# A two-layer image kernel written anew as an unrolled program: 2x2 sums stored and multiplied in the layer, row-scan sums and gates through DRAM

## The chip, the cores and the metric

The kernel runs on one core of one Trainium2 chip. The metric is device time in microseconds. TensorE's granted clock has two levels in this trace, full and half; PEclk gives their mean over a stretch as a share of full.

## What is computed

Layer 0 projects 256 channels to 16, filters each 256x256 plane in the frequency domain, projects back and adds the input. Layer 1 normalises the result, averages 2x2, projects to 128 values and 128 gates, convolves, runs a gated recurrence along rows and columns, both ways each, gates, projects, upsamples and adds.

```python
xp = jnp.einsum('bchw,mc->bmhw', x, w_in)              # x: (4, 256, 256, 256) float32, 16 channels m
fs = jnp.fft.fftshift(jnp.fft.fft2(xp, norm='ortho'), axes=(-2, -1))
...
x = x + jnp.einsum('bmhw,cm->bchw', x_enh, w_out)       # end of layer 0
...
y = y.reshape(B, C, h, DS, w, DS).mean(axis=(3, 5))     # 2x2 means, h = w = 128
y = jnp.einsum('oc,bchw->bohw', w_in, y)
y, gate = (y[:, :INNER], y[:, INNER:])                  # INNER = 128
y = jax.nn.silu(lax.conv_general_dilated(y, w_dw, ...)) # depthwise 3x3
s = (1.0 - d) * state + d * v                           # d = sigmoid(wd y + bd), v = wv y + bv
y = 0.5 * (rows + cols) * jax.nn.sigmoid(gate)          # scans along rows and along columns, both ways
y = jax.image.resize(einsum(w_out, y), (B, C, H, W), method='bilinear')
return residual + y
```

## The kernel before

Four images follow each other in hardware loops (`Fori`). Every engine has its program written by hand, in its own block, and semaphores order them. Five stages per image, with a meeting of all engines (`leave`) between them:

- **Project.** The input is read in 64 chunks of 1 MB (256 channels x 1024 pixels, rows of 4 KB) into eight slots of `SX`. Two chunks make a step p, 32 steps. Per step TensorE projects to 32 channels in four column groups (L518), ScalarE squares (L700) and copies out (L704) and stores 256 KB to `proj_d` from its own DMA queue (L706). VectorE sums 2x2 (L967, L972), TensorE multiplies the sums by `wpool` (L529), VectorE copies one product into `Y` (L978) and the other into one of two buffers `gstage` (L981). SyncE stores that as 256 KB of `gate_d` (L359); the copy two steps later waits for the store (`gate_out`). The store to `proj_d` is written `m (k n) -> k m n` with k = 4: four blocks of 32 rows.
- **Fourier.** Per channel forward1 (L548), forward2 (L557), inverse1 (L566), inverse2 (L575), eight matmul instructions each, with a ScalarE copy between them; each of the four has its own pair of PSUM banks. VectorE shapes the spectrum in four groups of four channels between all forwards and the inverses (L1006 to L1063). GpSimd splits the result into three bfloat16 parts (L844 to L847), which SyncE stores to `xs_d`.
- **Statistics.** Eight chunks, each a load from `xe_d` and one from `proj_d` of 512 KB, into four pairs of buffers. They are written `m (g n) -> g m n` with g = 8. TensorE multiplies by `gram` (L603), VectorE adds up.
- **Layer.** First the part of layer 0 is added into `Y`: 32 matmuls with `cmix` (L612), 32 adds (L1134), 32 normalising passes (L779). Then a row phase of 32 blocks of four rows: four taps of the convolution on TensorE (L634), five on VectorE (L1164), Silu (L795), two matmuls for the recurrence (L621, L622), three ScalarE passes (L786 to L789), a product (L1140) and two scans (L1143, L1145) on VectorE, the sum of the scans on GpSimd (L865). Then a column phase of 32 blocks with gates, scans and sums only, and last the gate phase of 32 blocks (L612, L1192, L812, L1185).
- **Out.** 32 steps of two chunks. VectorE upsamples (L1211 to L1218), TensorE multiplies by `wup` (float32, L668) and adds a bfloat16 product of six stacked parts (L669), VectorE adds to x (L1231), ScalarE's queue stores (L822). Per step DMA moves 2 MB in, 2 MB out and 384 KB of stacks, loaded as 48, 32 and 16 rows of 4 KB (L458 to L460).

A float32 matmul is two MATMUL instructions. SyncE issues every load.

Of the kernel before, what the change touches and what calls it, by code (L numbers as in the profile page):

```python
# [22 lines left out]
U16 = mybir.dt.uint16  # L23
# [20 lines left out]
YROWS = LOW + 3  # L44
# [60 lines left out]
def columns():  # L105

    c = np.zeros((P, 26), np.float32)
# [8 lines left out]
    c[:, 24] = 0.5  # L116
    c[:, 25] = 1
    c[0, 8:12] = 1
    for band in range(8):
        c[:, 16 + band] = part == band  # L120
    return c


def build(nc, B, x, out, t):
    ctx = ExitStack()
    with ctx:
# [33 lines left out]
        cmix = sb("cmix", [P, 8, SIDE])  # L160
        wscan = sb("wscan", [P, 4, P])
        wup = sb("wup", [P, SIDE])
        wstack = sb("wstack", [6 * CM, SIDE], BF16)
        gram = sb("gram", [P, P])
        ones = sb("ones", [P, P])
        taps = sb("taps", [P, 4, P])
        cols = sb("cols", [P, 26])
        vec = sb("vec", [P, 32])
        sums = sb("sums", [P, 224])
        stat = sb("stat", [P, 16])  # L170
        bank = ctx.enter_context(nc.psum_tensor("bank", [P, 8, 512], F32))

        kappa, negk, half_h, quart_h = (cols[:, i:i + 1] for i in range(4))
        gnw, gnb = vec[:, 0:2], vec[:, 2:4]
        bd, bv, hbd = [vec[:, 4:5], vec[:, 6:7]], [vec[:, 5:6], vec[:, 7:8]], [vec[:, 8:9], vec[:, 9:10]]
        half, one = cols[:, 24:25], cols[:, 25:26]
# [3 lines left out]
        sum_x, sum_xx, cross, sum_xe = sums[:, 0:64], sums[:, 64:128], sums[:, 128:136], sums[:, 136:144]  # L180
        rs, cshift = stat[:, 8:9], stat[:, 9:11]
        TE_TAPS = [0, 1, 2, 3]
        VE_TAPS = [4, 5, 6, 7, 8]


        def sv(a, n):
            return S[:, a:a + n]


        basis = [sv(5120 + q * 1024, 1024)[0:GK, :].bitcast(U16).rearrange("p (k n) -> p k n", k=16) for q in range(2)]  # L190
        basis16 = [sv(5120 + q * 1024, 1024)[0:GK, :].bitcast(BF16).rearrange("p (k n) -> p k n", k=16) for q in range(2)]
        wgain = [sv(784 + 8 * j, 8)[0:GK, :].bitcast(BF16) for j in range(3)]

        vert = [sv(q * 1024, 1024) for q in range(2)]
        pooled = [sv(2048 + q * 1024, 1024).rearrange("p (h n) -> p h n", h=2) for q in range(2)]
        pstage = [sv(4096 + q * 512, 512) for q in range(2)]
        gstage = [sv(5120 + q * 512, 512) for q in range(2)]
        junk = sv(6144, 1024).bitcast(BF16)

        freq = S[:, 0:8192].rearrange("p (m n) -> p m n", m=CM)  # L200
        img = [sv(8192 + m * 512, 512).rearrange("p (t n) -> p t n", t=2) for m in range(8)]
# [1080 lines left out]
```

## Time and profile before

| | us |
|---|---|
| median of 2 runs (5320.94 to 5340.64) | 5330.79 |
| the profiled execution | 5352.78 |
| its span | 5350.7 |

| | busy us | share |
|---|---|---|
| PE | 3986.6 | 75% |
| PE weight loads | 1740.8 | 33% |
| DVE | 3876.5 | 72% |
| ACT | 1701.4 | 32% |
| POOL | 825.4 | 15% |

DMA moved 1068.35 MB, 200 GB/s over the span; HBM read 685.25 MB and written 381.69 MB. The mean granted clock was 0.892. A share is a mean over five stages with different limits; what matters is how much each engine, and DMA, is busy within a stage. The first image starts at 98.5 us, the others at 1404, 2722 and 4030 us.

### The profile page before, as it was taken

The numbers are of one execution on the slowest core, as the hardware profiler recorded it, in microseconds if no ns is written. First come the engines' busy times: TensorE is split into PE (matmuls) and PEld (weight loads), VectorE is DVE, ScalarE is ACT, GpSimd is POOL, SyncE is SP. The second block draws the span as 40 slices with busy tenths as digits, with TensorE's granted clock in tenths as the row PEclk, the third lists the DMA queues.
The fourth block names the chain that finished last, engine by engine and source line by source line (L and its number), as shares of the span: only waits on it lengthen the run. The fifth ranks groups of instructions, "written<-read, shape, count | busy, mean of one in ns | idle before, by whom it ended". The sixth has DMA issues, their size and how long they took to land.

```text
span 5350.7 us, 53080 instructions
## 1 busy us (share of the span) xinstructions
PE 3986.6 (75%) x11732; PEld 1740.8 (33%) x11732; DVE 3876.5 (72%) x4784; ACT 1701.4 (32%) x2301; POOL 825.4 (15%) x612
## 2 busy tenths in 40 slices
PE   4786785788778587578877858758887785865887
PEld 2245231233225333123322633213332262321333
DVE  3555799877665579977766648997775664999776
ACT  3643334300354243420045414441005532444100
POOL 0004014300000411520000221251000022125100
PEclk9897897899899699789989979978998987997999
DMA  7853100599983400079998330008998823001999
GB/s 217 309 208 102 47 0 0 194 409 411 366 314 141 131 11 0 0 266 409 408 350 314 112 119 0 0 12 329 406 403 338 298 84 108 0 0 31 356 406 374
DMA packets 373489, 1068.35 MB, mean 200 GB/s; under 512 B 32422, under 2 KB 116358, under 8 KB 368254
## 3 DMA queue, kind: packets, MB, share of 16 engines
q1 hardware_dynamic: 286846, 765.04, 39.5%
q10 hardware_dynamic: 86528, 302.01, 14.0%
q8 instruction: 43, 0.70, 0.1%
q14 instruction: 72, 0.59, 0.0%
HBM read 685.25 MB, written 381.69 MB: 199 GB/s over the span
## 4 chain that ended last, share of the span: by engine, by line
DMA 35%; PE 25%; DVE 21%; issue 13%; SPq 2%; DVEq 2%; ACT 2%; POOL 1%; ACTq 0%; POOLq 0%
DMA gate_d<-SX 14%; DMA SX<-xs_d 12%; PE bank L668 10%; DVE SX L1145 7%; DMA SX<-proj_d 3%; DVE SX L1140 3%; DVE SX L1164 3%; PE bank L612 3%; PE bank L669 3%; PE bank L548 2%; DVE SX L1143 2%; PE bank L557 2%; DMA SX<-in_x 2%; DMA SX<-pe_d 1%; PE bank L634 1%
## 5 line engine op out<-in xcount | busy, mean ns | idle before, releaser
L668 PE MATMUL bank<-SX,wup 128*128 128x512 f32 x2048 | 1129.7, 634 | 259.2 <-DMA SX<-xs_d 220.3
L1231 DVE TENSOR_TENSOR SX<-SX,bank 128x1024 f32<-128x1024 f32 x512 | 618.7, 1219 | 387.9 <-PE bank L669 387.6
L668 PEld LDWEIGHTS bank<-SX,wup 128*128 128x128 f32 x2048 | 404.3, 202 | 700.4 <-issue 564.2
L621 PE MATMUL bank<-SX,wscan 128*128 (+1 forms) x512 | 337.5, 746 | 320.3 <-DVE SX L1140 285.4
L700 ACT ACTIVATE SX<-SX 128x2048 bf16<-128x2048 f32 x256 | 489.1, 1910 | 262.8 <-DMA SX<-in_x 227.1
L518 PE MATMUL bank<-SX,wproj 128*32 128x512 f32 x2048 | 311.3, 735 | 287.1 <-DMA SX<-in_x 230.5
L634 PE MATMUL bank<-Y,taps 128*128 (+1 forms) x1024 | 455.6, 597 | 86.0 <-DVE SX L1164 86.0
L529 PE MATMUL bank<-SX,wpool 128*128 128x512 f32 x1024 | 498.3, 632 | 0.0
L844 POOL TENSOR_TENSOR SX<-SX 128x512 f32<-128x512 f32 x64 | 82.2, 1285 | 2629.9 <-ACT SX L733 2629.9
L1143 DVE TENSOR_TENSOR_SCAN SX<-SX 128x516 f32<-128x516 f32 x256 | 432.2, 1688 | 31.2
L700 ACT ACT_TABLE_LOAD x32 | 41.1, 1283 | 1212.8 <-issue 1138.2
L669 PE MATMUL bank<-SX,wstack 96*128 96x512 bf16 x1024 | 407.3, 398 | 0.0
L1145 DVE TENSOR_TENSOR_SCAN SX<-SX 128x516 f32<-128x516 f32 x256 | 390.8, 1527 | 0.0
L786 ACT ACTIVATE SX<-bank,vec 128x512 f32<-128x512 f32 x256 | 175.7, 686 | 590.9 <-DVE SX L1145 442.0
L1164 DVE SCALAR_TENSOR_TENSOR SX<-Y,vec,SX 128x512 f32<-128x512 f32 x512 | 347.9, 747 | 0.0
L612 PE MATMUL bank<-SX,cmix 128*128 128x512 f32 x512 | 284.1, 670 | 84.3 <-DMA SX<-pe_d 60.8
L967 DVE TENSOR_TENSOR SX<-SX 128x1024 f32<-128x1024 f32 x256 | 311.9, 1218 | 23.0 <-issue 23.0
L622 PE MATMUL bank<-SX,wscan 128*128 (+1 forms) x512 | 320.2, 713 | 0.0
L529 PEld LDWEIGHTS bank<-SX,wpool 128*128 128x128 f32 x1024 | 196.8, 203 | 337.0 <-issue 336.1
L634 PEld LDWEIGHTS bank<-Y,taps 128*128 128x128 f32 x1024 | 189.1, 189 | 351.2 <-issue 351.2
L865 POOL TENSOR_TENSOR Y<-SX 128x512 f32 (+1 forms) x128 | 163.4, 1276 | 860.7 <-DVE SX L1145 860.7
L621 PEld LDWEIGHTS bank<-SX,wscan 128*128 128x128 f32 x512 | 93.7, 216 | 554.5 <-issue 553.4
(169 smaller groups left out, 5130.1 us busy)
## 6 DMA issues: line engine op xcount, KB each, us to landing
SX<-in_x SPq DMA_DIRECT2D x512, 1024.0 KB, 18.8
out<-SX ACTq DMA_DIRECT2D x256, 1024.0 KB, 10.0
proj_d<-SX ACTq DMA_DIRECT2D x128, 256.0 KB
gate_d<-SX SPq DMA_DIRECT2D x128, 256.0 KB, 15.7
SX<-gate_d SPq DMA_DIRECT2D x32, 1024.0 KB, 4.6
xs_d<-SX SPq DMA_DIRECT2D x192, 128.0 KB, 1.9
SX<-xs_d SPq DMA_DIRECT2D x128, 192.0 KB, 8.5
SX<-proj_d SPq DMA_DIRECT2D x64, 256.0 KB, 3.5
```

Source lines behind the costliest of these rows:

```text
L529: last = mm(bank[:, 2 + 2 * o + q, :], wpool[:, h, o * P:(o + 1) * P], pooled[q][:, h, :], start=h == 0, stop=h == 1)
L612: mm(bank[:, 6 + n % 2, :], cmix[:, n // 4, half * P:(half + 1) * P], pe_t[:, (n % 4) * 512:(n % 4 + 1) * 512], start=True, stop=True).the ...
L621: mm(bank[:, 2 + q, :], wscan[:, 2 * w, :], rhs, start=True, stop=True)
L622: mm(bank[:, 4 + q, :], wscan[:, 2 * w + 1, :], rhs, start=True, stop=True).then_inc(s["z_ps"], 1)
L634: last = mm(bank[:, q, :], taps[:, k, :], rhs, start=k == 0, stop=k == len(TE_TAPS) - 1)
L668: mm(bank[:, 2 * k + j, :], wup[:, h * P:(h + 1) * P], up[q][:, px], start=True, stop=False)
L669: last = mm(bank[:, 2 * k + j, :], wstack[:, h * P:(h + 1) * P], stack[q][:, px], start=False, stop=True)
L700: A(junk, xslot[c].rearrange("p h n -> p (h n)"), ACT.Square, accum_out=sum_xx[:, bass.ds(8 * i + c, 1)]).then_inc(s["square_done"], 1)
L1143: v.tensor_tensor_scan(out=fsc[q][:, 0:SCAN], data0=keep[q][:, 0:SCAN], data1=take[q][:, 0:SCAN], initial=0.0, op0=ALU.mult, op1=ALU.add)
L1145: v.tensor_tensor_scan(out=bsc[q][:, 1:SCAN + 1][:, ::-1], data0=keep[q][:, 1:SCAN + 1][:, ::-1], data1=take[q][:, 1:SCAN + 1][:, ::-1], i ...
L1164: stt(conv[q].rearrange("p (r w) -> p r w", w=LOW), src, dw[:, tap:tap + 1], acc, ALU.mult, ALU.add)\
L1231: tt(xv, xv, bank[:, 2 * k:2 * k + 2, :].rearrange("p k n -> p (k n)"), ALU.add).then_inc(s["added"], 1)
```

## The change

The program is written anew, with every loop unrolled in Python; slots follow the number of the chunk. A list of stages orders the work: A (project), B (Fourier), D (statistics and layer), E (out), then A and B of the next image. The functions could lay A or B beside D or E, but the order calls none of that (`other` is None), and all engines meet after each stage.

- **A.** Ring of six 1 MB slots. The 2x2 sums are stored, 512 KB per step, to `pool_d`, in place of the products with `wpool` and of the 256 KB to `gate_d`. The projection and its store to `proj_d` stay.
- **B.** One bank for fwd1 and inv1, one for fwd2 and inv2; forward of channel c and inverse of channel c - 3 take turns; VectorE shapes groups of two channels. The result is stored once, in float32. No GpSimd.
- **D.** Statistics with two pairs of buffers and a second float32 matmul (`twice`) in place of a VectorE pass. The 2x2 sums of xe are split into bfloat16 parts and stored six times 512 KB to `ps_d` (`m (g n) -> g m n`, g = 8). The layer is 71 steps: block j's product with `wpool` and `wpe` and normalising at step j, convolution at j + 2 (five taps TensorE, four VectorE), Silu at j + 3, recurrence at j + 4, scans at j + 5, sum (on VectorE) at j + 6; row sums go to `sum_d`. From step 36 the 32 column blocks, each with the gate half of the product, a tanh, a scaling and a store to `gate_d`.
- **E.** x is read and written by halves of the channels, rows of 8 KB. GpSimd adds `sum_d` and multiplies by `gate_d`, both loaded again (256 KB each per step). The part of layer 0 is a float32 matmul of 32 rows in each of four row groups (`wxe`), on `xe_c`, loaded from `xe_d` in four pieces per two steps.

```diff
-YROWS = LOW + 3
+YROWS = LOW + 9
...
+def DA_ORDER(b, nxt):
+
+    return [("D", b, None)]
+
+
+def EB_ORDER(b, nxt):
+
+    return [("E", b, None)] + ([("A", nxt, None), ("B", nxt, None)] if nxt else [])
+
+
+SLOTS = 6
+ROWSTEPS, STEPS = 36, 71
+PIECES = 76
+TE_TAPS = [0, 1, 2, 3, 8]
+VE_TAPS = [4, 5, 6, 7]
...
+def piece(k):
+
+    t, back = divmod(k, 2)
+    c = t // 2 - 3 * back
+    return ("fwd1 fwd2 inv1 inv2".split()[2 * back + t % 2], c) if 0 <= c < CM else (None, c)
...
+                else:
+                    sp.wait_ge(s["pool_done"], 64 * b + a + 1)
+                    sp.dma_start(pool_d[b, p], pooled[p % 2].rearrange("p h n -> p (h n)")).then_inc(s[f"pool_out{p % 2}"], 16)
+                    load_upto(use_of["A", b, a] + SLOTS - 2)
...
+                        px = xe_d[b, :, g * 4096:(g + 1) * 4096].rearrange("m (j k n) -> k j m n", j=2, k=4)
+                        for r in range(4):
+                            sp.dma_start(xe_c[g % 2][32 * r:32 * r + 32, :], px[r]).then_inc(s[f"xe_in{g % 2}"], 16)
...
+                    def low(j, o, dst):
+                        for h in range(2):
+                            mm(dst, wpool[:, h, o * P:(o + 1) * P], pl[j % 2][:, h, :], start=h == 0, stop=False)
+                        px = slice(j % 4 * 512, j % 4 * 512 + 512)
+                        mm(dst, wpe[:, o * P:(o + 1) * P], st[j // 4 % 2][:, px], start=False, stop=True).then_inc(s["low_ps"], 1)
...
+                        for r in range(4):
+                            g32 = slice(32 * r, 32 * r + 32)
+                            last = mm(bank[:, 2 * pair[r // 2] + r % 2, :], wxe[g32, p % 2, h * P:(h + 1) * P], xe_c[p // 2 % 2][g32, :],
+                                      start=False, stop=True)
...
+                            A(rst[q], bank[:, q, :], ACT.Tanh, scale=hrs, bias=hcs).then_inc(s["gtanh_done"], 1)
+                            act.wait_ge(s["gtanh_done"], n + 1)
+                            A(rst[q], rst[q], ACT.Identity, scale=0.5, bias=half).then_inc(s["g_st"], 1)
+                            act.wait_ge(s["g_st"], n + 1)
+                            act.dma_start(gate_d[b, j], rst[q]).then_inc(s[f"gate_out{q}"], 16)
```

Out on SyncE's queue, before: one turn's two steps. `SX<-in_x` is a pair of 1 MB chunks, `SX<-xs_d` the stacks.

```order
335 L453 DMA SX<-in_x 128x2x1024 x2
336 L455 REGISTER_ALU
337 L458 DMA SX<-xs_d 48x2048
338 L459 DMA SX<-xs_d 32x2048
339 L460 DMA SX<-xs_d 16x2048
340 L453 DMA SX<-in_x 128x2x1024 x2
```

And in the change, stage E, two steps:

```order
210 L502 DMA Z<-xe_d 32x1x512 x4
211 L495 DMA Z<-sum_d 128x512
212 L495 DMA Z<-gate_d 128x512
213 L377 DMA ring<-in_x 128x2048 x2
214 L495 DMA Z<-sum_d 128x512
215 L495 DMA Z<-gate_d 128x512
216 L377 DMA ring<-in_x 128x2048 x2
```

Three wide stack loads per step have become, per two steps, four loads of 32 partitions each from `xe_d` and four of 128 partitions.

TensorE in the row phase, before (a loop's turn holds two blocks of this kind; `taps` is the convolution, `wscan` the recurrence, and 0 to 3 loop instructions stand between):

```order
228 L634 MATMUL bank<-Y,taps 128x512
229 L639 ISA
230 L619 ISA
231 L621 ISA
232 L621 MATMUL bank<-SX,wscan 128x512
233 L622 MATMUL bank<-SX,wscan 128x512
```

And one step of the change between steps 4 and 31:

```order
114 L655 MATMUL bank<-Y,wscan 128x512
115 L658 MATMUL bank<-Y,wscan 128x512
116 L672 MATMUL bank<-Y,taps 128x512 x5
117 L637 MATMUL bank<-Z,wpool 128x512 x2
118 L639 MATMUL bank<-Z,wpe 128x512
```

Six float32 matmuls per block (four taps, two of the recurrence) have become nine and one in bfloat16; the 32 `cmix` matmuls ahead of the row phase and the 32 behind the column phase are gone.

## Rows read from the trace of the kernel before

**Rows 1.** Busy time by stage of the second image; the first line names the columns.

```profile
core 0: us, PE busy (x) PEld busy (x) DVE busy (x) ACT busy (x) POOL busy (x), PEclk, DMA share, GB/s
1397.00:1668.00 271.00, 200.99 (x769) 67.81 (x770) 160.63 (x256) 156.25 (x168) 0.00 (x0) 0.89 0.81 306
1668.00:1820.00 152.00, 123.03 (x512) 104.91 (x511) 93.55 (x156) 59.36 (x109) 63.42 (x48) 0.87 0.28 86
1820.00:1888.00 68.00, 27.81 (x34) 8.89 (x34) 29.38 (x65) 1.49 (x2) 0.31 (x1) 0.58 0.45 137
1888.00:1922.00 34.00, 33.37 (x65) 10.41 (x66) 21.33 (x31) 24.43 (x30) 0.98 (x8) 0.96 0.04 15
1922.00:2303.00 381.00, 264.59 (x513) 99.88 (x511) 360.94 (x369) 153.53 (x228) 121.76 (x80) 0.88 0.03 6
2303.00:2355.00 52.00, 42.30 (x72) 12.79 (x73) 39.33 (x61) 26.04 (x32) 20.02 (x16) 0.86 0.73 261
2355.00:2712.00 357.00, 298.46 (x759) 124.29 (x758) 258.39 (x247) 0.00 (x0) 0.00 (x0) 0.94 1.01 400
```

**Rows 2.** Chain of work that ended last, project stage: start us, us, what.

```profile
1426.72 16.20 DMA gate_d<-SX
...
1613.71 14.52 DMA gate_d<-SX
```

**Rows 3.** Busy time by stretch, columns as in rows 1: stretches of DMA.

```profile
1641.00:1647.00 6.00, 2.58 (x17) 0.65 (x16) 2.06 (x5) 4.01 (x4) 0.00 (x0) 0.85 0.26 105
1822.00:1850.00 28.00, 9.78 (x11) 3.52 (x12) 7.51 (x13) 0.00 (x0) 0.00 (x0) 0.56 0.54 135
1858.00:1873.00 15.00, 10.21 (x13) 3.02 (x12) 9.81 (x16) 0.00 (x0) 0.00 (x0) 0.59 0.51 209
2400.00:2700.00 300.00, 246.66 (x631) 102.14 (x629) 219.99 (x210) 0.00 (x0) 0.00 (x0) 0.95 1.02 405
```

**Rows 4.** DMA issues, whole run: names, engine, count, size, us to landing.

```profile
SX<-in_x SPq DMA_DIRECT2D x512, 1024.0 KB, 18.8
proj_d<-SX ACTq DMA_DIRECT2D x128, 256.0 KB
gate_d<-SX SPq DMA_DIRECT2D x128, 256.0 KB, 15.7
```

**Rows 5.** Timeline, project stage, TensorE: start us, us, engine, line, what.

```profile
1652.27 1.92 PE L518 MATMUL bank<-SX,wproj 128*32 128x512 f32 x16 [0.39 <-DMA SX<-in_x]
```

**Rows 6.** Timeline, Fourier stage: one direction of one channel, and a copy.

```profile
1677.03 1.89 PE L557 MATMUL bank<-fwd,SX 128*128 128x256 f32 x8
1677.23 0.60 ACT L717 ACTIVATE SX<-bank 128x512 f32<-128x512 f32 x1 [1.13 <-PE bank L548]
1678.75 1.89 PE L548 MATMUL bank<-fwd,SX 128*128 128x256 f32 x8
```

**Rows 7.** Timeline, statistics: one chunk's two float32 matmuls.

```profile
1838.88 3.77 PE L603 MATMUL bank<-SX,gram 128*128 128x512 f32 x4 [4.50 <-DMA SX<-proj_d]
```

**Rows 8.** Timeline, row phase of the first image.

```profile
705.16 7.13 PE L634 MATMUL bank<-Y,taps 128*128 x16 [1.62 <-DVE SX L1164]
705.57 5.45 DVE L1164 SCALAR_TENSOR_TENSOR SX<-Y,vec,SX 128x512 f32<-128x512 f32 x8
...
711.80 1.23 DVE L1143 TENSOR_TENSOR_SCAN SX<-SX 128x516 f32<-128x516 f32 x1
712.95 1.21 DVE L1145 TENSOR_TENSOR_SCAN SX<-SX 128x516 f32<-128x516 f32 x1
```

**Rows 9.** Groups by line, row phase: names, count, busy us, mean ns, idle before.

```profile
L1140 DVE SCALAR_TENSOR_TENSOR SX<-bank,vec,SX 128x512 f32<-128x512 f32 x31 | 22.7, 733 | 0.0
L786 ACT ACTIVATE SX<-bank,vec 128x512 f32<-128x512 f32 x31 | 21.3, 686 | 64.1 <-DVE SX L1145 53.5 <-PE bank L622 10.6
```

**Rows 10.** Chain of work that ended last, out stage.

```profile
2404.53 0.22 PE bank L669
2404.75 0.86 PE bank L668 x2
```

More of the change, by code:

```diff
@@ L192, in build @@
[L192 to L201, printed above, removed]
@@ new lines, in build @@
+        rg_in0 rg_in1 pl_gate y_fin xe_in0 xe_in1 up_rows up_ready up_ps added"""
+        s = {n: ctx.enter_context(nc.semaphore(n)) for n in names.split()}
+        order = stages(B)
+        uses, use_of = [], {}
+        for kind, b, other in order:
+            owner = ("E", b) if kind == "E" else ("A", b) if kind == "A" else ("A", other)
+            if kind in "AE" or (kind == "D" and other is not None):
+                for i in range(64):
+                    use_of[owner + (i,)] = len(uses)
+                    uses.append(owner + (i,))
@@ L606, in _ @@
-                mm(bank[:, 4, 0:2], ones[:, :], stat[:, 0:2], start=True, stop=True).then_inc(s["tot_ps"], 1)
-                leave(pe, "end_stats", b)
-                def correct(n, half, added, product):
-                    pe.wait_ge(s[added], freed(b * 32 + n))
-                    mm(bank[:, 6 + n % 2, :], cmix[:, n // 4, half * P:(half + 1) * P], pe_t[:, (n % 4) * 512:(n % 4 + 1) * 512],
-                       start=True, stop=True).then_inc(s[product], 1)
-                for n in range(32):
-                    correct(n, 0, "corr_add", "corr_ps")
@@ L829, in _ @@
+            for q in range(SLOTS):
+                act.wait_ge(s[f"x_out{q}"], 16 * max([m for u, m in enumerate(stored) if u % SLOTS == q]))
         @block.gpsimd
@@ L920, in _ @@
+            ts(twice[:, :], yv(640, 128), 2.0, None, ALU.mult)
             ts(wup[:, :], wup[:, :], 1.0 / 128, None, ALU.mult)
[L922 to L927 removed]
@@ L948, in _ @@
-            st.wait()
-            st.done(ts(gains[:, :, 0:2 * P], gains[:, :, 0:2 * P], quart_h, half_h, ALU.mult, ALU.add))
+            for j in range(2):
+                ts(wxe[:, j, :], yv(256, 256), cols[:, 16 + j:17 + j], None, ALU.mult)
             dve.wait_ge(s["te_setup"], 1)
@@ new lines, in _ @@
+            tt(gram[:, :], yv(512, 128), bank[:, 4, 0:P], ALU.mult)
+            R = 6 * CM
+            w32, p16, acc = bank[0:R, 5, 0:SIDE], [yv(3840 + 128 * j, 128)[0:R, :].bitcast(BF16) for j in range(3)], yv(4224, 256)[0:R, :]
+            r1 = yv(4480, 256)[0:R, :]
+            su.done(v.tensor_copy(p16[0], w32)); su.wait()
+            su.done(tt(r1, w32, p16[0], ALU.subtract)); su.wait()
+            su.done(v.tensor_copy(p16[1], r1)); su.wait()
+            su.done(tt(r1, r1, p16[1], ALU.subtract)); su.wait()
@@ new lines, in _ @@
+            su.done(ts(gains[0:1, :, P:2 * P], gains[0:1, :, P:2 * P], 0.5, None, ALU.mult)); su.wait()
+            for j in (1, 3):
+                su.done(tt(corner[:, :, j], extra[:, :, j // 2], extra[:, :, GA1B - GA1 + j // 2], ALU.add)); su.wait()
+                su.done(ts(corner[:, :, j], corner[:, :, j], 0.25, 1.0, ALU.mult, ALU.add))
+            for j, slot in ((0, 0), (2, P)):
+                su.done(ts(corner[:, :, j], gains[:, :, slot], 0.5, 1.0, ALU.mult, ALU.add))
+            su.wait()
```

1673 lines of the change are left out of this document (820 added, 853 removed).

## The prediction

> **What bounds the kernel now.** I cut the second image into its stages with the busy times by stretch [rows 1]; their sum, 1315 us, is a quarter of the span but for the 98 us of setup. The reader is to see that each stage has another limit. In the out stage DMA's share is 1.01: pure transfer. In the row and column phases DMA is idle and VectorE is busy 361 of 381 us. The Fourier stage hands one plane from TensorE to ScalarE and back. The project stage is the odd one: DMA's share is 0.81, and no engine is busy more than 201 of 271 us.
>
> The chain of waits explains it [rows 2]: twelve waits for `gate_d` stores from 1426.72 to 1613.71, one per two steps, so (1613.71 - 1426.72)/11/2 = 8.50 us a step. The stretches of DMA say why [rows 3]. With all engines at work they move 405 GB/s, 25.3 GB/s each. While only the tail of `proj_d` stores and what shares its engines is under way (1641 to 1647) the share is 0.26 and the rate 105 GB/s: four of sixteen engines. In the statistics, whose loads have g = 8 outermost, it is 0.51 and 209 GB/s: eight. The number of engines follows the outermost dimension of the DRAM side. Take them to be the same ones each time. Then the four of `proj_d` carry per step, by the sizes of [rows 4], 2 x 1024/16 KB of x (2 x 2.59 us), 256/16 KB of gates (0.65) and 256/4 KB of projections (2.59): 8.42 us against the 8.50 seen, while the other twelve carry 5.83. So four engines bound the project stage.
>
> The Trainium skill says this as a rule (DMA: Bandwidth & Descriptors, section "Why a DMA increments its semaphore by 16 and not by 1"): a copy runs on the largest number up to 16 that divides the slowest dimension of both sides, on the lowest-numbered engines. By that rule the `xe_c` loads below would sit on engines 0 and 1; the trace agrees for 4 and 8.
>
> **Stage A.** 512 KB of sums per step take the place of 256 KB of gates: 1.30 for 0.65 us on each engine. The four busy ones now need 5.18 + 1.30 + 2.59 = 9.07 us, 32 steps 290 us, against 32 x 8.42 = 270 for a stage of 271. The look-ahead of four chunks is enough: loads for a step are issued when the sums of the previous one are done, some 5 us before the queue would run dry. TensorE keeps the projection alone, 1.92 us per step in four column groups [rows 5], VectorE the sums (161 us now, copies among them). Four x loads of stage E are issued in A's tail, 4 x 2.59 = 10 us. A becomes 301: **+30**.
>
> **Stage B.** Eight matmul instructions need 1.89 us with the filling, 1.73 from start to start (1677.03 to 1678.75), the copy 0.60 [rows 6], and from the end of one to the start of the next over a copy I count 0.67. Forward and inverse share a bank, so a channel costs 1.89 + 0.67 + 1.73 + 1.89 + 0.67 + 1.73 = 8.6 us for four planes; 13 channels with both, and 3 + 3 with one direction at 4.4, give 138. TensorE is busy 81% and at a mean clock as now (0.87) loses 13. VectorE's chain for a group of two (about 20 instructions of 256 columns, 11 us, and two passes of ScalarE) ends about when its inverse is due; I allow 5, and 4 for the last store. 160 against 152: **+8**.
>
> **Stage D, statistics.** Today chunks arrive at 135 GB/s for the first half and 209 for the second [rows 3], 1 MB each: 7.8 and 5.0 us. With two buffers a chunk is also queued behind its predecessor's use: four float32 matmuls, twice the 3.77 us that two take at half clock [rows 7], one VectorE pass of 1.2, some 1 us to start a load. (7.5 + 1.2 + 1 + 7.8)/2 = 8.8 and (7.5 + 1.2 + 1 + 5.0)/2 = 7.4, four of each, 65, and 3 to start. Behind them six stores on eight engines at 209 GB/s, 6 x 2.5 us, with copies before and a load after: 20. 88 us, against 68 + 34 for statistics and `cmix` phase [rows 1]: **-14**.
>
> **Stage D, layer.** A float32 matmul of 512 columns is 0.86 us (16 instructions in 7.13 with the filling [rows 8]), one in bfloat16 0.22 [rows 10]. Row phase: 9 x 0.86 + 0.22 and about 0.4 for four changes of source = 8.35 us on TensorE. VectorE has four taps of 0.68 (8 in 5.45), the product 0.73 [rows 9] and a short wait behind it, 0.86, two scans at 1.15 from start to start, a sum of 0.69: 6.6 us [rows 8], ScalarE less than 5. So TensorE, today covered by VectorE (6.6 with a fifth tap and without the sum), becomes the bound: 28 full steps, 234 us. Ahead of them four steps at half clock, since TensorE has idled, 26 us; behind them 24. Column phase: VectorE 0.86 + 2.3 + 0.69 = 3.9, TensorE 4 x 0.86 + 0.22 = 3.7, ScalarE three passes of about 0.7 ([rows 9] has one), two more of 0.7, and 0.56 in which it issues a store: 4.3. With a few half-clock windows 4.7, 32 blocks 150, and 6 to finish. 440 against 381 + 52: **+7**. GpSimd no longer works beside the scans, which is why I take the short ones.
>
> **Stage E.** Per step 2 MB in and 2 MB out, 10.36 us on every engine (the rows of 8 KB in place of 4 KB are taken at the same rate); sums and gates 512/16 KB, 1.30. The loads from `xe_d` are `[2, 16, 512]` in DRAM, outermost two, so two engines, always the same: 128 KB per step, 64 KB each, 2.59 us. These two need **14.25 us** a step, the rest 11.7. Now it is 10.36 + 384/16 KB (0.97) = 11.33, 32 of which give 363 for a stage of 357. 32 x 14.25 = 456, less 13 for five chunks loaded in A and D: 443, **+86**. Under this lie TensorE (8 x 0.86 and the row groups, 8.8 to 13.8), VectorE (258/32 = 8.1) and GpSimd (two passes of 1.3 and an edge). Bounds of the unknown: if those loads went to sixteen engines 0.32 us in place of 2.59, 73 us less an image; if their packets were as slow as the first statistics' (135 for 209 GB/s), 1.4 us more a step, 45 more an image.
>
> **Sum.** 30 + 8 - 14 + 7 + 86 = +117 an image, +468. Setup gains about 5 (the small stores that end it queue behind six x loads). 5351 + 473 = 5824 as a span. The medians lie 20 us below the profiled execution. **5800 us.**
>
> **Rivals.**
> - *Narrow copies are hidden.* If the few engines' extra share lay under other work, a step of A would need 5.18 + 1.30 + 0.65 = 7.1 us (228 + 10 us, -33) and E 12.0 a step (370, +13): 117 becomes -20 an image, 5250. It decides where A's step is 7.1 and not 9.1. Against it: 8.50 seen for 8.42 reckoned.
> - *Only the new two-engine loads are hidden*, A as forecast: +44 an image, 5510. For it: no copy on two engines is in the trace.
> - *TensorE bounds E.* If the four row groups ran one after the other, 16 x 0.86 = 13.8 us, 14.7 at the clock of the out stage (0.94), over 15 with the changes between shapes: 485, +42 an image more, 5965. Against it: column groups overlap [rows 5], sixteen instructions in 1.92 us where full width would need 6.9. By the Trainium skill (TensorEngine Tiling (Array Packing), section "Tiling Modes") row tiles execute independently too, but a change of mode drains the array; no row here shows that.
> - *The row phase loses its clock.* TensorE would be busy throughout; at 0.88 the 234 us become 266, 5930.
>
> **How the numbers follow.** Forecast 0.60; TensorE or slow packets in E 0.15; clock or stalls in B and D 0.10; only the new loads hidden 0.08; all hidden 0.07. The forecast's own range is 5700 to 5900, with the neighbours **5500 to 6000**; outside lie the hidden case and sums of mishaps. 2% is about what a measurement of this kernel tells from none. All hidden gives same 0.05 and faster 0.02, and same gets 0.01 more for stages shorter than reckoned: faster 0.02, same 0.06, slower 0.92.
>
> **What would show it.** A: a step of 9.1 us, DMA share near 0.8, waits for x or the sums' store. B: pairs of planes 8.6 us apart per channel. Row steps of 8.3 us with TensorE over 95% busy and clock 1.0. E: a step of 14.2 us, DMA share about 0.85 and a rate near 345 GB/s, with long landings of x loads; a share of 1.0 and 12 us would refute the two engines, TensorE without idle time would make it the bound. The prediction is wrong most simply if E's step is not within 13.5 to 14.8.

## The result and the profile after

The changed kernel takes **6705.11 us** (median of 2 runs, 6701.75 to 6708.47) against 5330.79: 1.259 times the kernel before, 95% interval 1.254 to 1.264. The profiled execution has a span of 6700.0 us. The forecast was 5800, range 5500 to 6000: right in sign, 900 us short.

The page, busy time by engine, the costliest groups and the DMA issues (columns of the groups: busy us, mean ns of one | idle before, and what ended it):

```profile
PE 4217.6 (63%) x12884; PEld 1746.3 (26%) x12884; DVE 3289.5 (49%) x4760; ACT 1696.6 (25%) x2310; POOL 340.2 (5%) x428
...
L706 PE MATMUL bank<-Z,wup 128*128 128x512 f32 x2048 | 1193.4, 724 | 1238.6 <-DVE ring L1222 1165.8
...
L1196 DVE SCALAR_TENSOR_TENSOR Z<-Y 128x520 f32<-128x520 f32 x128 | 89.7, 701 | 1397.5 <-POOL Y L888 1367.3
...
L884 POOL TENSOR_TENSOR Y<-Y,Z 128x512 f32<-128x512 f32 x128 | 150.7, 1178 | 3874.0 <-DMA Z<-gate_d 3874.0
...
ring<-in_x SPq DMA_DIRECT2D x512, 1024.0 KB, 10.9
out<-ring ACTq DMA_DIRECT2D x256, 1024.0 KB, 4.6
```

No engine is busy two thirds of the time, and the loads of x land in 10.9 us where they took 18.8 [rows 4]: the DMA queues are shorter than before, not longer. VectorE waits 1367 us for GpSimd, which is itself busy 5% and waits for loads of `gate_d`. The second image by stage, to be held against [rows 1]: A, B, statistics, the layer in three stretches, E:

```profile
core 0: us, PE busy (x) PEld busy (x) DVE busy (x) ACT busy (x) POOL busy (x), PEclk, DMA share, GB/s
1753.00:2051.00 298.00, 113.88 (x512) 21.69 (x512) 117.40 (x192) 147.31 (x160) 0.00 (x0) 0.61 0.86 320
2051.00:2213.00 162.00, 126.67 (x512) 99.65 (x512) 78.88 (x288) 52.22 (x89) 0.00 (x0) 0.94 0.16 50
2213.00:2310.00 97.00, 38.60 (x66) 15.18 (x66) 25.64 (x60) 3.92 (x3) 1.07 (x8) 0.71 0.46 137
2310.00:2340.00 30.00, 26.79 (x54) 10.78 (x55) 6.01 (x8) 7.57 (x10) 0.00 (x0) 0.84 0.23 75
2340.00:2568.00 228.00, 228.00 (x546) 100.23 (x545) 184.54 (x230) 95.72 (x144) 0.00 (x0) 1.00 0.35 103
2568.00:2717.00 149.00, 139.47 (x299) 53.32 (x297) 141.85 (x147) 115.60 (x167) 0.00 (x0) 0.99 0.62 204
...
2900.00:3300.00 400.00, 217.28 (x589) 73.92 (x588) 147.56 (x144) 0.00 (x0) 45.87 (x54) 0.74 0.62 222
```

Stage E runs from 2717 to the next image's first square at 3404, 687 us. Its middle, the last row, is the odd one: nothing in it is at its limit, DMA's share is 0.62 at 222 GB/s where the out stage had 1.02 and 405 [rows 3].

| stage | forecast us | measured us | difference |
|---|---|---|---|
| A | 301 | 298 | -3 |
| B | 160 | 162 | +2 |
| D, statistics | 88 | 97 | +9 |
| D, layer | 440 | 407 | -33 |
| E | 443 | 687 | **+244** |

The sum is +219 an image; four times that is 876, the whole miss (6700 - 5824 = 876). E alone is more than that, since the layer took less than forecast.

What stands still in stage E? The waits between 2900 and 3100 of the second image, each engine's largest (waiting instruction, what it waited for, us in total, times, longest):

```profile
POOL Y L884 <- DMA Z<-gate_d: 180.3, 9, 23.5
DVE Z L1196 <- POOL Y L888: 112.6, 9, 15.4
...
PE bank L706 <- DVE ring L1222: 97.7, 9, 13.7
```

```profile
SPq L377 <- DMA out<-ring: 134.6, 12, 18.2
SPq L502 <- PE bank L709: 25.0, 5, 5.4
```

Read from top to bottom they close a circle: GpSimd waits for a load, VectorE for GpSimd, TensorE for VectorE's adds, and SyncE, which issues the load, for a store of the sum that VectorE adds. One and a half turns in the timeline (start us, us, engine, line, what):

```profile
3007.52 2.35 DVE L1222 TENSOR_TENSOR ring<-ring,bank 128x1024 f32<-128x1024 f32 x2
...
3013.80 0.33 SPq L377 DMA_DIRECT2D ring<-in_x  x1
...
3014.65 0.43 SPq L495 DMA_DIRECT2D Z<-gate_d  x1
...
3021.69 1.18 POOL L884 TENSOR_TENSOR Y<-Y,Z 128x512 f32<-128x512 f32 x1 [15.43 <-DMA Z<-gate_d]
...
3024.41 0.70 DVE L1196 SCALAR_TENSOR_TENSOR Z<-Y 128x520 f32<-128x520 f32 x1 [8.34 <-POOL Y L888]
...
3025.64 2.35 DVE L1222 TENSOR_TENSOR ring<-ring,bank 128x1024 f32<-128x1024 f32 x2
...
3037.54 2.58 SPq L502 DMA_DIRECT2D Z<-xe_d  x4
...
3040.63 0.43 SPq L495 DMA_DIRECT2D Z<-gate_d  x1
...
3047.34 1.18 POOL L884 TENSOR_TENSOR Y<-Y,Z 128x512 f32<-128x512 f32 x1 [22.96 <-DMA Z<-gate_d]
```

The adds of a chunk end at 3009.87; their store has landed when SyncE goes on at 3013.80; only then does it reach the loads of sums and gates for step p+2, which land 7.0 us after the last was issued; GpSimd needs 2.7 us for two passes and an edge, VectorE 1.2 for `rows_up`, and only behind that stand the adds of the next step's chunk (3025.64). That turn is 18.1 us. In the next one SyncE also waits in `load_enhanced`, which loads the part of layer 0 from `xe_d`, for matmuls (up to 3037.54) and issues four transfers; that turn is 25.7 us. Two turns, 3003.57 to 3047.34, are 43.8 us for two steps, 21.9 a step.

In the code: `rows_up(p + 2)` at h == 1 stands ahead of the adds of chunk 2p+1 and waits for the gating of step p+3; that is asked for at i = 2p+2 behind `load_upto(i - 1)`, which waits for the store of chunk 2p-1. So the adds of chunk 2p+1 hang on the store of 2p-1: the loop spans one step, and all its latencies add up once per step.

### The profile page after: what moved, and what is told of

Its sections match the earlier page's. It is cut to its first block and busy times, and to the rows that moved or that the text cites. A ratio compares the mean times of both kernels' runs of the same rounds, so it can differ in the third digit from the quotient of the medians.

```text
span 6700.0 us, 40065 instructions
## 1 busy us (share of the span) xinstructions
PE 4217.6 (63%) x12884; PEld 1746.3 (26%) x12884; DVE 3289.5 (49%) x4760; ACT 1696.6 (25%) x2310; POOL 340.2 (5%) x428
## 3 DMA queue, kind: packets, MB, share of 16 engines
q10 hardware_dynamic: 72192, 335.57, 12.3%
## 5 line engine op out<-in xcount | busy, mean ns | idle before, releaser
L706 PE MATMUL bank<-Z,wup 128*128 128x512 f32 x2048 | 1193.4, 724 | 1238.6 <-DVE ring L1222 1165.8
L728 ACT ACTIVATE Z<-ring 128x2048 bf16<-128x2048 f32 x256 | 489.4, 1912 | 2439.4 <-POOLq L333 2064.2
L706 PEld LDWEIGHTS bank<-Z,wup 128*128 128x128 f32 x2048 | 422.2, 223 | 1946.9 <-DVE ring L1222 1304.9
L564 PE MATMUL bank<-ring,wproj 128*32 128x512 f32 x2048 | 454.0, 1035 | 717.8 <-DMA ring<-in_x 665.1
L1196 DVE SCALAR_TENSOR_TENSOR Z<-Y 128x520 f32<-128x520 f32 x128 | 89.7, 701 | 1397.5 <-POOL Y L888 1367.3
L1222 DVE TENSOR_TENSOR ring<-ring,bank 128x1024 f32<-128x1024 f32 x512 | 601.4, 1216 | 272.7 <-PE bank L709 272.2
L672 PE MATMUL bank<-Y,taps 128*128 128x512 f32 x1280 | 570.9, 592 | 6.9 <-ACT Y L833 6.9
L637 PE MATMUL bank<-Z,wpool 128*128 128x512 f32 x1024 | 492.8, 604 | 90.1 <-DMA Z<-ps_d 83.5
L709 PE MATMUL bank<-Z,wxe 32*128 32x512 f32 x2048 | 341.7, 742 | 0.0
L1149 DVE TENSOR_TENSOR_SCAN Z<-Z 128x516 f32<-128x516 f32 x256 | 312.0, 1219 | 0.0
L1142 DVE TENSOR_TENSOR_SCAN Z<-Z 128x516 f32<-128x516 f32 x256 | 309.2, 1208 | 0.0
L655 PE MATMUL bank<-Y,wscan 128*128 128x512 f32 x512 | 296.7, 661 | 12.3 <-ACT Y L830 12.3
L658 PE MATMUL bank<-Y,wscan 128*128 128x512 f32 x512 | 297.4, 662 | 2.7 <-DVE Z L1137 2.7
## 6 DMA issues: line engine op xcount, KB each, us to landing
ring<-in_x SPq DMA_DIRECT2D x512, 1024.0 KB, 10.9
```

The lines of the kernel that those rows point to most:

```text
L564: last = mm(bank[32 * k:32 * k + 32, 7, :], wproj[:, h, :], src[k // 2][:, a:a + 512], start=h == 0, stop=h == 1)
L637: mm(dst, wpool[:, h, o * P:(o + 1) * P], pl[j % 2][:, h, :], start=h == 0, stop=False)
L655: mm(bank[:, 2 + q, :], wscan[:, 2 * col, :], rhs, start=True, stop=True).then_inc(s["z_ps"], 1)
L658: mm(bank[:, 4 + q, :], wscan[:, 2 * col + 1, :], rhs, start=True, stop=True).then_inc(s["v_ps"], 1)
L672: last = mm(bank[:, i % 2, :], taps[:, n, :], rhs, start=n == 0, stop=n == len(TE_TAPS) - 1)
L706: mm(bank[:, 2 * pair[e] + m, :], wup[:, h * P:(h + 1) * P], up[p % 2][:, a:a + 512], start=True, stop=False)
```

## The experiments

The first question is whether this circle of waits, called the loop from here on, sets the time of stage E, and which of its members count; the second, whether the copies on few engines cost what the prediction gave them. "E step" is the mean distance of GpSimd's first additions from the fifth to the last of the second image, 27 steps. Every run has its own ratio to the kernel before on the same chip; e8, e11 and e12 have their figures in their own paragraphs. Some expectations use other readings: 699 us for a stage E of 687, 18.9 for e2's step and 14.18 for e1's.

| kernel | us | ratio to before | E step us |
|---|---|---|---|
| changed kernel | 6705 | 1.259 | 21.9 |
| e1 four gating buffers | 5786 | 1.086 | 14.3 |
| e2 rows_up behind adds | 6389 | 1.199 | 18.5 |
| e3 xe_d loads on 16 | 6437 | 1.208 | 20.0 |
| e4 projections' store split | 6435 | 1.207 | 22.3 |
| e5 gating loads first | 6437 | 1.203 | 19.7 |
| e6 = e2 + e5 | 6249 | 1.168 | 17.9 |
| e7 = e1 + e3 | 5537 | 1.035 | 12.3 |
| e9 gating loads from GpSimd | 5811 | 1.088 | 14.3 by the loads of x, as GpSimd runs ahead |
| e10 = e1 + e3 + e4 | 5291 | 0.990 (0.989 to 0.992) | 12.4 |
| e13 = e6 + e3 | 6045 | 1.130 | 16.1 |
| e14 = e6, asked one chunk earlier | 6062 | 1.133 | 16.6 |

**e1: four buffers for sums and gates.**

```diff
-        Rl = [zv(14416 + q * 512, 512) for q in range(2)]
+        Rl = [zv(6144 + q * 512, 512) for q in range(4)]
...
-                        if h == 0 and p + 2 < 32:
-                            load_gating(p + 2)
+                        if h == 0 and p + 4 < 32:
+                            load_gating(p + 4)
```

> Stage E alone is edited: the tiles that hold sums and gates for the gating (Rl, Gl) are four deep instead of two, and SyncE issues the loads for step p+4 instead of p+2. Same bytes, same number of transfers. Theory L (a loop through the queues): in the second image a turn of stage E takes 43.8 us for two steps (GpSimd's first addition at 3003.57 and 3047.34), because the adds of a chunk stand behind rows_up, that behind GpSimd, that behind the loads of sums and gates, those in SyncE's queue behind the wait for the store of an earlier chunk, and that behind the adds of the step before. With four buffers the loop closes over three steps instead of one, so some 21.9/3 = 7.3 us a step, and no longer binds. What comes next is then the two engines that I gave the loads of xe_d, 14.25 us a step, 32 x 14.25 = 456 plus some 15 of start and end, against 699: four times 228 less, 5790 us; and if those loads bind nothing, about 12 us a step, four times 300 less, 5500 us. Rival T (the two-engine loads, in truth slower than I reckoned, set 21.9 us a step): nothing changes, 6700 us. VectorE's waits for GpSimd (1397 us in all before its line 1196) vanish by L and stay by T.

Measured 5786.14 us. The loop no longer binds, and the time that the two engines with the `xe_d` loads need appears where it was reckoned, 14.3 us a step. Stage E's middle, busy time and DMA issues (median us to landing last):

```profile
2550.00:2850.00 300.00, 230.48 (x676) 81.09 (x676) 182.01 (x172) 0.00 (x0) 65.29 (x63) 0.86 0.88 340
```

```profile
Z<-gate_d SPq DMA_DIRECT2D x22, 256.0 KB, 18.9
```

The loads of `gate_d` now take 18.9 us to land, 2.7 times the 7.0 of the changed kernel, and it costs nothing: nobody stands waiting for them. The forecast's 5800 us is met here, but partly by luck: against it stage E is 8 us longer an image (451 for 443, from 2486 to the next image's first square at 2937), and in the changed kernel, whose statistics and layer are the same, these are 9 longer and 33 shorter.

**e2: `rows_up` behind the adds.**

```diff
-                        if h == 1 and p + 2 < 32:
-                            rows_up(p + 2)
                         xs = x_ready(dve, "E", b, i)
...
+                        if h == 1 and p + 2 < 32:
+                            rows_up(p + 2)
```

> Stage E alone, two lines moved on VectorE: rows_up(p + 2) stands behind the two adds of chunk 2p+1 instead of ahead of them. No transfer changes. Theory L: the adds of a chunk then wait for sums and gates that were asked for three chunks earlier, not two, so the loop of 21.9 us carries three chunks: 2/3 x 21.9 = 14.6 us a step, close above the 14.25 of the two engines. 32 x 14.6 + 15 = 482 against 699, four times 217 less: 5840 us (5750 to 6000). Theory T: 6700 us, unchanged.

Measured 6389.19 us: a gain of 316 from two moved lines, but 18.5 us a step, not 14.6. The order on VectorE alone is part of the loop, but the loop did not keep its length when it spanned one chunk more: `cols_up`, 2.3 us, now stands in it ahead of the adds, and the loads of `gate_d` land in 10.1 us in the median instead of 7.0.

**e3: the loads of `xe_d` on sixteen engines.**

```diff
-rearrange("m (j k n) -> k j m n", j=2, k=4)
+rearrange("m (j k n) -> k m j n", j=2, k=4)
...
```

The weights' rows are put in the same order.

> Stage E alone: the loads of xe_d take the same bytes to the same tile at the same place of SyncE's queue, but with the 16 channels outermost in DRAM instead of the two strips (the rows of wxe and its mask are permuted to match, so the result is the same). Theory L: the landing of these loads isn't in the loop; the step stays near 21.9 us and the time between 6600 and 6705 us. Theory T: the two engines are relieved, E falls toward 12 us a step, 5500 to 5800 us.

Measured 6437.00 us, between the two: 268 less. The loop stays the limit (20.0 us a step), but I had left the two engines out of it, and they are in:

```profile
3002.22 1.17 POOL L884 TENSOR_TENSOR Y<-Y,Z 128x512 f32<-128x512 f32 x1 [14.52 <-DMA Z<-gate_d]
...
3020.58 0.60 SPq L495 DMA_DIRECT2D Z<-gate_d  x1
...
3023.64 1.17 POOL L884 TENSOR_TENSOR Y<-Y,Z 128x512 f32<-128x512 f32 x1 [18.73 <-DMA Z<-gate_d]
...
3041.51 1.17 POOL L884 TENSOR_TENSOR Y<-Y,Z 128x512 f32<-128x512 f32 x1 [15.18 <-DMA Z<-gate_d]
```

The long turns fall from 25.7 to 21.4 us, the short ones stay (18.1, 17.9). The difference is the landing of the one load that stands behind a group of `xe_d` loads: there `gate_d` landed 6.7 us after its issue in the changed kernel (3040.63 to 3047.34) and lands in 3.1 us here (3020.58 to 3023.64). The reading that fits is that a load over sixteen engines has landed when its slowest part has, and that behind the `xe_d` group (256 KB on two engines, at 25.3 GB/s each an estimate of 5.2 us) two of its parts are late.

**e4: the store of the projections in four transfers of 32 channels.**

```diff
...
-act.dma_start(proj_d[b, :, p * 2048:(p + 1) * 2048].rearrange("m (k n) -> k m n", k=4), pstage[q])
+for k4 in range(4):
+    act.dma_start(proj_d[b, :, p * 2048 + k4 * 512:p * 2048 + k4 * 512 + 512], pstage[q][32 * k4:32 * k4 + 32, :])
...
```

> Stage A alone: the store of a step's projections is issued as four transfers of 32 channels x 512 pixels (32 outermost) instead of one with 4 outermost. Theory F (four engines bound stage A, as in the prediction): each engine then carries 2 x 2.59 + 1.30 + 0.65 = 7.1 us a step in place of 9.07 (the stage measured 298 us, 9.3 a step), 32 x 2.2 = 70 us less an image, four times: 6430 us (6400 to 6480), and the DMA share of the stage rises to about 1.0. Rival G (stage A's loads come too late because they are issued only when sums are done, whatever the engines do): 6690 to 6710 us, and ScalarE's three more issues of about 0.5 us a step show nowhere.

Measured 6434.51 us. Stage A's steps are 7.1 us apart (the 32 copies from 1675.47 to 1895.92), against 9.0 in the changed kernel (1757.58 to 2035.31). Theory F said 7.1, and the share is near 1:

```profile
1720.00:1920.00 200.00, 99.54 (x440) 25.39 (x440) 93.44 (x157) 116.66 (x133) 0.00 (x0) 0.61 0.97 386
```

Four engines bounded stage A: with the same bytes on sixteen engines it is shorter, though three more issues stand on ScalarE.

**e5: gating loads ahead of the loads of `xe_d`**, one block moved in SyncE's queue.

```diff
-                        if h == 0 and p % 2 == 0 and p // 2 + 1 < 16:
-                            load_enhanced(p // 2 + 1)
                         if h == 0 and p + 2 < 32:
                             load_gating(p + 2)
+                        if h == 0 and p % 2 == 0 and p // 2 + 1 < 16:
+                            load_enhanced(p // 2 + 1)
```

> The changed kernel with one block moved in SyncE's queue: in each second step of stage E the loads of sums and gates are issued ahead of the four loads of xe_d instead of behind them. Theory L': the turns of the loop alternate between 25.7 and 18.1 us because in every second step the loads of sums and gates also stand behind load_enhanced, which waits for matmuls two chunks younger than the store that the queue waits for otherwise (25 us of waits in 200), needs 2.6 us to issue four transfers, and puts two of the sixteen engines 2.6 us behind. With the order changed every turn is of the short kind, about 18 us: 32 x 18 = 576 plus 15, against 699, four times 108 less: 6270 us (6200 to 6400). If only the store's landing and the fixed chain make the loop, and load_enhanced is innocent, the alternation stays and so does 6700 us.

Measured 6437.49 us, 19.7 us a step, more than the 18 expected. `load_enhanced` is in the loop, but the move takes it out of one place and puts it into another: the turns alternate still, between some 17 and 22 us. In SyncE's queue the next wait for a slot of x, and the gating loads of the following step, now stand behind `load_enhanced`. How much each of these is worth was not tried.

**e6: both moves.**

> The same move in SyncE's queue together with the move on VectorE of the earlier run (rows_up behind the adds), which gave 18.9 us a step where I had expected 14.6. Theory L': what held it was load_enhanced's wait for the matmuls of chunk 2p-1, which closes the loop over two chunks in every second step; with both moves the loop spans three chunks everywhere, 2/3 x 18 = 12 us a step, under the 14.25 of the two engines that carry the loads of xe_d. So the two engines bind: 32 x 14.25 + 15 = 471, 5790 us, as with four buffers. If the loop has another member that I don't see, it stays above 6100.

Measured 6248.70 us, 17.9 us a step where 12 to 14.25 was expected. Adds, the loads that they set free, and the adds that hang on these:

```profile
2963.79 2.35 DVE L1220 TENSOR_TENSOR ring<-ring,bank 128x1024 f32<-128x1024 f32 x2 [3.62 <-PE bank L709]
...
2974.69 1.01 SPq L495 DMA_DIRECT2D Z<-sum_d  x1
2975.74 0.43 SPq L495 DMA_DIRECT2D Z<-gate_d  x1
...
2987.04 1.18 POOL L884 TENSOR_TENSOR Y<-Y,Z 128x512 f32<-128x512 f32 x1 [26.57 <-DMA Z<-gate_d]
...
2991.11 1.23 DVE L1206 SCALAR_TENSOR_TENSOR Z<-Z 128x1024 f32<-128x1024 f32 x1
2992.26 1.22 DVE L1207 SCALAR_TENSOR_TENSOR Z<-Z 128x1024 f32<-128x1024 f32 x1
2993.39 2.35 DVE L1220 TENSOR_TENSOR ring<-ring,bank 128x1024 f32<-128x1024 f32 x2
```

29.6 us from add to add over three chunks. The loop spans one chunk more, as meant, but grew. Held against the short turn of 18.1 us in the changed kernel, this one has 4.6 us more from the end of the adds to SyncE's going on (the store's landing, 8.55 for 3.93), 4.3 more from the issue of the `gate_d` load to its landing (11.30 for 7.04), and 2.3 for `cols_up` (L1206, L1207), which the move put ahead of these adds: with 0.3 of small gaps that is the whole 11.5. In the median the store lands in 8.8 us here against 4.0 in stage E of the changed kernel, the gates in 8.7 against 7.0.

**e7: four buffers and `xe_d` on sixteen.**

> Four buffers for sums and gates together with the loads of xe_d spread over sixteen engines. With four buffers stage E measured 14.18 us a step, where I had reckoned 14.25 for the two engines. If these bound it, the spread loads leave 10.36 + 1.30 + 0.32 = 12.0 us a step on every engine, 2.2 less, 32 steps 70, four images 280: 5500 us, with a DMA share of stage E near 1.0. If something else binds at 14.2 (TensorE, the loop, the six slots of x), it stays at 5786 us.

Measured 5537.13 us, 12.3 us a step for 12.0 reckoned:

```profile
2480.00:2750.00 270.00, 233.26 (x739) 82.80 (x738) 188.74 (x186) 0.00 (x0) 58.62 (x69) 0.94 1.02 415
```

Now the stage is pure transfer, as the out stage was [rows 3]. With e1 this shows the price of the two engines by itself: 14.3 us with `[2, 16, 512]`, 12.3 with 16 outermost. By the Trainium skill (DMA: Bandwidth & Descriptors, section "Why a DMA increments its semaphore by 16 and not by 1") a copy takes the largest number of engines up to 16 that divides the slowest dimension of both sides, the lowest-numbered ones. The runs agree with the number for 4 (e4) and for 2 (e1 against e7), by what the steps took.

**e8: the kernel before with the projections' store split**, the edit of e4.

> The kernel before, with the store of the projections issued as four transfers of 32 channels (32 outermost in DRAM) instead of one with 4 outermost; all else as it was. If four engines bound its project stage at 8.50 us a step, each engine now carries 2 x 2.59 + 0.65 + 0.65 = 6.5 us, and the next limits are VectorE (201 of 271 us busy, 6.3 a step) and the handing over between engines: 7.0 to 7.3 us a step, 32 x 1.3 = 42 us an image, 5330 - 170 = 5160 us (5100 to 5220). If the stage was bound by waits for the gates' buffers and not by engines, 5330 us as before.

Measured 5273.39 us, ratio 0.987 (0.984 to 0.990): 78 us less and not 170, a small gain that its interval keeps clear of none. ScalarE's groups in the second image's project stage:

```profile
L700 ACT ACTIVATE SX<-SX 128x2048 bf16<-128x2048 f32 x64 | 122.3, 1910 | 64.0 <-issue 59.8
L704 ACT ACTIVATE SX<-bank 128x512 f32<-128x512 f32 x32 | 18.5, 578 | 0.0
...
L700 ACT ACT_TABLE_LOAD x8 | 10.3, 1283 | 394.3 <-issue 394.3
```

Per step the two squares with a read between them take 4.04 us, the copy 0.58, and the four issues with their gaps 2.37: ScalarE waits for no transfer in the middle of the stage and takes 6.99 us, and in every fourth step a table load makes it 8.8. DMA's share is 0.98 there (1500 to 1600), so transfers are close behind. The copies go from 1397.49 to 1630.09, 7.5 us a step; in the kernel before they go from 1409.52 to 1654.26, 7.9. Two errors of mine: the 8.50 of the twelve waits [rows 2] is not the stage's mean, and the three added issues stand on an engine that had little to spare.

**e9: gating loads issued by GpSimd**, each pair behind the edge copy that frees the buffer (`y_fin` of step p); two buffers as in the changed kernel. SyncE's calls of `load_gating` go.

```diff
+                        if p + 2 < 32:
+                            load_gating(p + 2)
```

> Stage E alone: two buffers for sums and gates as in the changed kernel, but their loads are issued by GpSimd itself, the next pair as soon as the multiplication has freed a buffer, instead of by SyncE behind the waits for stores and matmuls. Theory L (the loop goes through SyncE's in-order queue, not through the number of buffers): the loop is cut as well as with four buffers, and the step falls to the two engines' 14.2 us, 5790 us (5750 to 5900; what a transfer issued by GpSimd costs is in no trace so far). If the loop needed the deeper buffers, because 256 KB loads land 7 to 19 us after their issue, the step stays over 16 us and the time over 6000 us.

Measured 5810.87 us, 25 above e1. Stage E loads 42 chunks of x in 300 us (2550 to 2850), 14.3 us a step as in e1. So two buffers are enough once the loads stand in another queue; four buffers (e1) are the other cure. GpSimd's wait for them falls from 3874 to 202 us:

```profile
L885 POOL TENSOR_TENSOR Y<-Y,Z 128x512 f32<-128x512 f32 x128 | 155.2, 1212 | 203.4 <-DMA Z<-gate_d 202.4
L878 POOL DMA_DIRECT2D Z<-sum_d x128 | 74.0, 578 | 1634.0 <-DVEq L333 1634.0
```

GpSimd pays 0.54 to 0.58 us for each issue and has the time. The Trainium skill (Trainium Kernel Development and Optimization, section "Key Constraints") says that to issue from several engines only saves the sequencer's issue time. Here it saved 894 us, and not by issue time: the loads no longer stand behind other transfers' waits.

**e10: four buffers, `xe_d` on sixteen, store split.**

> The three edits that each gave what its theory said, together: four buffers for sums and gates, the loads of xe_d on sixteen engines, and the store of the projections split in four. They touch different stages or different limits, so their gains should add: 5537 us with the first two, less the 270 us that the third gave alone: 5265 us, 1 to 2% below the kernel before.

Measured 5290.85 us: the gains add, less 26 us. The new program without its three faults is 1% below the kernel before, a small difference.

**e11: the stages overlapped**, nothing else.

```diff
-    return [("D", b, None)]
+    return [("D", b, nxt)]
-    return [("E", b, None)] + ([("A", nxt, None), ("B", nxt, None)] if nxt else [])
+    return [("E", b, nxt)]
```

> The changed kernel with its own stage table set otherwise (two lines): the project stage of the next image runs inside the statistics and the layer of this one, its Fourier stage inside stage E. Nothing else. In the second image the stages are 298, 162, 504 and 699 us. The layer is bound by TensorE (97% busy) and takes 61 us of projection and 117 us of VectorE sums more: about 600 us. Stage E is bound by its loop and leaves TensorE idle 45% of the time, but SyncE's queue gets the Fourier loads and stores and their waits in addition: 720 to 850 us. (600 + 780) against 1663 for three of four images: 6705 - 850 = 5850 us (5600 to 6200).

Measured 5933.03 us, ratio 1.111. An image costs 1391 us (first gating additions at 1214.01 and 2605.09). VectorE still waits 1395 us for GpSimd ahead of L1196, and the 31 steps of the first image's E, from 1214.01 to 1913.66, are 22.6 us each, where the changed kernel has 20.7 (1075.00 to 1716.59). The loop still sets the stage, and what is laid beside it makes it 1.9 us a step longer.

**e12: overlapped, gating loads from GpSimd, `xe_d` on sixteen, store split.**

> Stages overlapped, gating loads issued by GpSimd (four buffers don't fit beside the Fourier stage's tiles), loads of xe_d on sixteen engines, projections' store split. Without the loop stage E is bound by transfers or TensorE: 12 us a step for DMA, 384 us, and on TensorE 300 us plus 127 of Fourier matmuls: about 470 us. The layer about 580 us. Three images at 1050 us, the first one's A and B 390, the last one's D and E 890, setup 100: 4530 us; with some loss where queues wait on each other 4500 to 5000 us, 6 to 15% below the kernel before.

Measured 4806.06 us, ratio 0.899 (0.897 to 0.901): **10% faster than the kernel before**. An image costs 1143 us (1147.4 to 2290.8). Against e10, which has the same three faults mended but no overlap, that is 485 us less.

```profile
PE 3861.7 (80%) x12884; PEld 1677.9 (35%) x12884; DVE 3340.5 (69%) x4760; ACT 1669.9 (35%) x2310; POOL 534.1 (11%) x684
```

Apart from GpSimd's (194 us more, of which its 256 issues are 143) the busy times are near those of the changed kernel (PE 8% less, at a higher mean clock, 0.907 for 0.798); the span is 28% shorter.

**e13 and e14: why e6 stayed at 17.9.** e13 adds the edit of e3. e14 asks for the gating loads one chunk earlier (`load_gating(p + 3)` at i = 2p + 1), so that the loop spans four chunks.

> The run with both moves (gating loads ahead of the loads of xe_d, rows_up behind the adds) took 17.9 us a step in stage E where I had expected at most 14.25. Here the loads of xe_d are spread over sixteen engines in addition. If the two engines that carry them set the remaining length (the loads of sums and gates land 10 to 12 us after their issue because two of their sixteen parts stand behind those of xe_d), the loop falls to some 14 us a step or less: 6249 - 4 x 32 x 4 = 5740 us. If that landing is late because the loads stand behind two x loads and a store of 1 MB, which use all engines, little changes: 17 to 18 us a step, 6150 to 6250 us.

> Both moves again, and the loads of sums and gates asked one chunk earlier in SyncE's queue, ahead of one more wait for a store. With the two moves the adds of a chunk came 29.6 us after those of the chunk whose store they hang on, three chunks before. Theory L: the rate is the length of the loop divided by the chunks that it spans; over four chunks 29.6/4 = 7.4 us a chunk, 14.8 us a step, against 17.9: 6249 - 4 x 32 x 3.1 = 5850 us (5780 to 5950, the lower end where the two engines bind at 14.25). If the loop isn't what limits the stage with the moves made, nothing changes: 6249 us.

Measured 6045.35 and 6061.95 us, 16.1 and 16.6 us a step: both help, neither as much as expected. DMA issues in stage E of e6, and of e14:

```profile
out<-ring ACTq DMA_DIRECT2D x41, 1024.0 KB, 8.8
...
Z<-gate_d SPq DMA_DIRECT2D x22, 256.0 KB, 8.7
```

```profile
out<-ring ACTq DMA_DIRECT2D x42, 1024.0 KB, 8.1
...
Z<-gate_d SPq DMA_DIRECT2D x21, 256.0 KB, 9.1
```

So the two engines hold 1.8 us of e6's step, and one chunk more of span is worth 1.3, not 3.1. In both, as in e6, the store and the gates land later than in the changed kernel (4.0 and 7.0), which takes back part of the gain. Why they do was not tried: x loads, stores and `load_enhanced` all stand near them.

## Why the prediction missed, point by point

- **Stage E, +86 forecast, +330 measured: the step that failed.** The sentence "Under this lie TensorE (8 x 0.86 and the row groups, 8.8 to 13.8), VectorE (258/32 = 8.1) and GpSimd" took the stage's time as the largest of its resources. It compared sums of work and never followed one datum round: from the gating load through GpSimd and `rows_up` to the adds, their store, and back into SyncE's queue. With the loop at 21.9 us a step no resource's sum of work bound the stage; the two engines counted only as a part of the loop (e3). As a lower bound the term was sound: 14.25 reckoned, 14.3 measured once the loop no longer bound (e1, e9), 12.0 and 12.3 without the two engines (e7).
- **All four rivals were resources or hidden transfers too**; none was a wait in a queue, though the code in the change shows both of its halves (`min(p + 2, 32)` ahead of the adds, `load_gating` behind `load_upto`). The range could not hold what none of its cases held.
- **The sign that I gave** ("wrong most simply if E's step is not within 13.5 to 14.8", a share of 0.85 and 345 GB/s) did its work: 21.9, 0.62 and 222.
- **Stage A, 301 forecast, 298 measured.** Steps of 9.0 us between copies for 9.07, share 0.86. The four engines are shown by e4: 7.1 a step with the store spread, 7.1 reckoned. What the prediction gave as support, 8.50 seen for 8.42, holds for the stretch of the twelve waits only: over the whole project stage, whose first chunks of x are asked for ahead of it, the copies are 7.9 apart (e8).
- **Stage B, 160 and 162.** Right. Clock 0.94 for 0.87.
- **Statistics, 88 and 97**: right in direction, 9 us short; not followed further.
- **The layer, 440 and 407.** TensorE is the bound in the row phase as said, busy 228.00 of 228, but a step is 7.95 us, not 8.35:

```profile
2399.59 4.45 PE L672 MATMUL bank<-Y,taps 128*128 128x512 f32 x10
2403.88 1.88 PE L637 MATMUL bank<-Z,wpool 128*128 128x512 f32 x4
...
2407.54 4.45 PE L672 MATMUL bank<-Y,taps 128*128 128x512 f32 x10
```

  Ten halves take 4.29 us to the next group's start, so 18 take 7.72 and the bfloat16 one 0.22: the 0.4 for changes of source does not exist. Nor are there four steps at half clock: the granted clock is 0.84 in the first 30 us, which is half clock for about a third of them, and 1.00 behind. The column phase took 149 us for 156.
- **Rivals.** Narrow copies hidden: refuted in A and E (e4, e7). TensorE bounds E by row groups one after another: refuted by the last steps of E, which need no more gating loads and run at full clock without a gap, 4.70 us a chunk:

```profile
1739.82 1.14 PE L709 MATMUL bank<-Z,wxe 32*128 32x512 f32 x8
1740.89 3.70 PE L706 MATMUL bank<-Z,wup 128*128 128x512 f32 x8
1744.52 1.14 PE L709 MATMUL bank<-Z,wxe 32*128 32x512 f32 x8
```

  Eight instructions of 32 rows start and are past in 1.07 us, where eight of full height take 3.63. By the Trainium skill (TensorEngine Tiling (Array Packing), section "Tiling Modes") row tiles run independently, but changing mode drains the array. The first is seen. For the second there is an estimate: eight halves of full height at the row phase's 0.429 us are 3.43, and a quarter of that for the row tiles is 0.86, so of the 4.70 us a chunk 0.4 are left for both changes of mode. The row phase's clock did not fall.

## What to carry to other kernels

Before you take a stage's time as the largest of its resources, follow one buffer round its loop: who frees it, in whose in-order queue the refill stands, behind which waits, and how many chunks later the result is asked for; the stage takes at least the loop's length divided by the chunks that it spans. A load must not stand in a queue behind waits that hang on its own result: issue it from the engine that frees its buffer (e9), or make it several steps deeper (e1). Read each transfer's outermost dimension: a few KB on two or four engines can bound a stage, and the same bytes with 16 outermost cost a fraction of it (e7: 2.0 us a step less), as long as the extra issues fall on an engine with time to spare (e8).

## What was not expected of the hardware

- A narrow copy that nobody waits for can hold up a wide one behind it: with the loads of `xe_d` spread, the `gate_d` load behind them landed in 3.1 us instead of 6.7, every second turn of the loop was 4.3 us shorter and the run 268 us (e3).
- The time to landing is no property of a load: the same 256 KB of `gate_d` landed in 7.0 us in the changed kernel, 8.7 in e6 and 18.9 in e1. Nor is it set by the traffic alone: with GpSimd issuing it, it landed in 8.3 us at 343 GB/s (e9), where from SyncE's queue it took 18.9 at 340 (e1). A loop's length read from one kernel need not hold in the next (e2, e6, e14).
- A transfer issued by GpSimd occupied it for 0.54 to 0.58 us (e9), one issued by SyncE its queue for 0.43 (rows of the changed kernel).
